# A transformer block on eight cores: second value weights in a place of their own, queries and keys eight heads ahead

**Trace summary.** How to read it: one execution, slowest core, us unless ns; L and a number is a source line. 1 busy time by engine, 2 the same in 40 slices (tenths; PEclk the granted TensorE clock), 3 DMA queues, 4 the chain that set the end, 5 groups by cost and what they waited for, 6 DMA issues and landing times.

```text
span 385.2 us, 6111 instructions; the slowest of 8 cores (370.4 to 385.2 us)
## 1 busy us (share of the span) xinstructions
PE 343.3 (89%) x2132; PEld 300.8 (78%) x2132; DVE 255.8 (66%) x468; ACT 209.2 (54%) x360; POOL 131.4 (34%) x115
## 2 busy tenths in 40 slices
PE   2899999499999999888887799799999999999991
PEld 1578878388898889777666587599999999999970
DVE  4595017457566567858577758699986776788354
ACT  2432026346475566657478743767875575575311
POOL 0758647165355353467494500400000000000003
PEclk9999999789999999999898989999999999999997
DMA  6940794846345165758758040699999998620003
GB/s 197 328 139 10 220 225 148 245 142 183 118 141 174 57 165 164 183 206 274 229 150 314 2 165 0 202 304 328 334 351 343 372 352 287 257 67 2 0 3 113
DMA packets 27132, 72.16 MB, mean 187 GB/s; under 512 B 5477, under 2 KB 10741, under 8 KB 24406
## 3 DMA queue, kind: packets, MB, share of 16 engines
q1 hardware_dynamic: 27098, 71.73, 58.3%
HBM read 64.38 MB, written 7.42 MB: 186 GB/s over the span
## 4 chain that ended last, share of the span: by engine, by line
PE 67%; DMA 7%; issue 7%; ACT 7%; DVE 7%; POOL 4%; SPq 0%; DVEq 0%; ACTq 0%; POOLq 0%
PE bank L599 22%; PE bank L438 11%; PE bank L634 11%; PE bank L414 9%; PE bank L560 4%; PE bank L541 3%; DMA w_raw<-in_w_qk 3%; DVE probs L969 2%; PE bank L533 2%; POOL wv_lo L1141 2%; PE bank L483 2%; ACT pt_hi L732 2%; DMA qk_dram<-qk_parts 2%; DMA k_stack<-qk_dram 1%; ACT probs L725 1%
## 5 line engine op out<-in xcount | busy, mean ns | idle before, releaser
L991 DVE TENSOR_TENSOR pt_lo<-bank,pt_hi 128x256 fp32r<-128x256 f32 x64 | 35.6, 558 | 39.0 <-ACT pt_hi L732 37.6
L1116 POOL TENSOR_TENSOR rstd<-var_eps,neg_half 128x1 f32<-128x1 f32 x10 | 5.5, 550 | 155.2 <-DVE var_eps L859 155.2
L725 ACT ACTIVATE probs<-probs,neg_max 128x256 f32<-128x256 f32 x64 | 38.1, 613 | 28.0 <-DVE neg_max L969 25.6
L935 DVE TENSOR_REDUCE w_max<-gu_raw 128x1 f32<-128x1024 int32 (+1 forms) x44 | 52.0, 1186 | 0.0
L599 PE MATMUL bank<-yt_hi,gu_hi 128*128 128x256 f32 (+1 forms) x352 | 49.1, 283 | 0.7 <-ACT yt_hi L761 0.7
L599 PE MATMUL bank<-yt_lo,gu_hi 128*128 128x256 f32 (+1 forms) x352 | 49.1, 283 | 0.0
L749 ACT ACTIVATE gu_hi<-gu_raw 128x1024 fp32r<-128x1024 int32 (+1 forms) x44 | 45.1, 1032 | 6.3 <-PE bank L483 3.1
L599 PEld LDWEIGHTS bank<-yt_hi,gu_hi 128*128 128x128 f32 (+1 forms) x352 | 46.2, 188 | 2.5 <-ACT yt_hi L761 1.0
L599 PEld LDWEIGHTS bank<-yt_lo,gu_hi 128*128 128x128 f32 (+1 forms) x352 | 45.1, 189 | 0.0
L969 DVE CUSTOM_DVE_ANT_0 probs<-bank,mask 128x256 f32<-128x256 f32 x64 | 33.1, 551 | 17.8 <-PE bank L533 17.5
L1148 POOL TENSOR_TENSOR w_lo<-w_raw,w_hi 128x1024 fp32r<-128x1024 f32 x16 | 39.3, 2456 | 1.3
(11 more groups left out here) (96 smaller groups left out, 677.1 us busy)
## 6 DMA issues: line engine op xcount, KB each, us to landing
gu_raw<-in_w_gu SPq DMA_DIRECT2D x21, 1024.0 KB, 11.3
wd_raw<-in_w_down SPq DMA_DIRECT2D x21, 512.0 KB, 12.9
w_raw<-in_w_qk SPq DMA_DIRECT2D x16, 512.0 KB, 5.5
k_stack<-qk_dram SPq DMA_DIRECT2D x24, 256.0 KB, 4.9
wv_raw<-in_w_v SPq DMA_DIRECT2D x8, 512.0 KB, 8.5
qk_dram<-qk_parts SPq DMA_DIRECT2D x16, 256.0 KB, 2.5
wo_raw<-in_w_out SPq DMA_DIRECT2D x8, 512.0 KB, 6.4
q_stack<-qk_dram SPq DMA_DIRECT2D x24, 128.0 KB
```

What stands on the lines that cost most here:

```text
L725: nc.scalar.activation(pr, pr, ACT.Exp, bias=neg_max[:, m % 2, i:i + 1], scale=-1.0).then_inc(exp_done, 1)
L935: nc.vector.tensor_reduce(top, src, AX.XY if w < 2 else AX.X, ALU.max, apply_absolute_value=True).then_inc(seen, 1)
L991: nc.vector.tensor_tensor(pt_lo[n % 2][at], tr_bank[i][:, 0:WIDTH[i]].rearrange("p (j q) -> p j q", q=P), pt_hi[n % 2][at].bitcast(F32), A ...
```

**Starting point.**

| | before |
|---|---|
| time, median of 3 runs | 389.38 us (388.25 to 390.56) |
| profiled execution | 387.04 us, span of its slowest core (core 6) 385.2 us |
| spans of the cores | 370.4 (core 2) to 385.2 us |
| PE, DVE, ACT, POOL busy on core 6 | 343.3, 255.8, 209.2, 131.4 us |

**Computes.**

```python
x = L0_attn_x                                    # (4, 512, 1024) float32
x = x + _layernorm(attention(_layernorm(x), w_qkv, b_qkv, w_out, b_out))
x = x + _layernorm(ffn(_layernorm(x), w_gate, s_gate, w_up, s_up, w_down, s_down))

def attention(x):                                # 32 heads of 32, causal, alibi
    q, k, v = split(x @ w_qkv.T + b_qkv)
    scores = q @ k.T / sqrt(32) + slopes[:, None] * arange(1 - S, 1)
    p = softmax(where(causal, scores, -1e9))
    return (p @ v) @ w_out.T + b_out
def ffn(x):                                      # weights are int32 in -127..127, inner size 2752
    g, u = (x @ w_gate.T) * s_gate, (x @ w_up.T) * s_up
    return ((silu(g) * u) @ w_down.T) * s_down
```

**Change tried.** The second half of the value weights is fetched to `wv2_raw`, at the address of `o_hi` and `o_lo` (the output tiles of attention, first written later), right after the constants and with no wait for the first value product. ACT splits its hi part and DVE its lo part ahead of the loop; before, POOL and DVE did that inside the loop. Queries and keys run 8 heads ahead: 12 matmuls more are done before step 0, items end at even steps, and each step with a new item first issues the load of later weights and then the stack transfers. The second value product takes 6 matmuls in each of steps 0 to 15. The loads of the output weights begin at step 18 in place of 16, and the output projection is filled in from step 24 in place of 25. The change of `late` concerns only a second pass of the feed-forward layer that runs for larger integer weights than these inputs have.

```diff
--- before.py
+++ after.py
@@ -32,15 +32,17 @@
 QK = 2 * PASSES * KC
 QK_STEP = QK // HPG
 ITEM_STEPS = HPG // 2
-QK_LEAD = 7
+QK_LEAD = 8
+PRE = QK_LEAD // ITEM_STEPS
 QK_DONE = HEADS - QK_LEAD
 VP = PASSES * KC
 VHEADS = HEADS // 2
-V2_FIRST, V2_STEP = HPG, 8
+V2_FIRST, V2_STEP = 0, 6
 LAST = HEADS + 3
 O_FIRST = QK_DONE
 WO_EARLY = 2
 BIAS_STEP = QK_DONE - 3
+WO_FIRST = QK_DONE - 6
 RING = 3
 IT = -(-INTER // P)
 IF = INTER // P
@@ -147,6 +149,7 @@
         o_hi = sb("o_hi", [P, KC, QW], F32R)
         o_lo = sb("o_lo", [P, KC, QW], F32R)
         x_in = [sb(f"x_in{t}", [P, DIM], F32, at=probs_at + 4 * KB * t) for t in range(TT)]
+        wv2_raw = sb("wv2_raw", [P, KC, N], F32, at=o_hi_at)
 
 
         wo_raw = sb("wo_raw", [P, KC, DIM], F32, at=wv_at)
@@ -195,6 +198,7 @@
         x_loaded = [sem(f"x_loaded{t}") for t in range(1, TT)]
         xn_ready, x_tr, xt_hi_ready, xt_lo_ready = sem("xn_ready"), sem("x_tr"), sem("xt_hi_ready"), sem("xt_lo_ready")
         wv_loaded = [sem(f"wv_loaded{k}") for k in range(KC // 2)]
+        wv2_loaded = [sem(f"wv2_loaded{k}") for k in range(KC // 2)]
         wv_hi_ready, wv_lo_ready = sem("wv_hi_ready"), [sem(f"wv_lo_ready{k}") for k in range(KC // 2)]
         v_done, v_hi_ready, v_lo_ready = sem("v_done"), sem("v_hi_ready"), sem("v_lo_ready")
         w_loaded = [sem(f"w_loaded{n}") for n in range(RING)]
@@ -259,11 +263,10 @@
                 wait(sp, qk_done, n - RING + 1)
                 sp.dma_start(w_raw[n % RING][:], w_qk[n // 2, n % 2]).then_inc(w_loaded[n % RING], 16)
 
-            def load_wv(half, first, last):
-
-                wait(sp, v_done, half * TT)
+            def load_wv(first, last):
+
                 for k in range(first, last):
-                    sp.dma_start(wv_raw[:, 2 * k:2 * k + 2, :], w_v[half, k]).then_inc(wv_loaded[k], 16)
+                    sp.dma_start(wv_raw[:, 2 * k:2 * k + 2, :], w_v[0, k]).then_inc(wv_loaded[k], 16)
 
             def stack(item):
 
@@ -291,11 +294,11 @@
             for n in range(OH):
                 sp.dma_start(x_in[0][:, n * N:(n + 1) * N], x[0:P, n * N:(n + 1) * N]).then_inc(x0_loaded[n], 16)
             sp.dma_start(ident[:], ident_in).then_inc(ident_loaded, 16)
-            load_wv(0, 0, KC // 2 - 1)
+            load_wv(0, KC // 2 - 1)
             for t in range(1, TT):
                 sp.dma_start(x_in[t][:], x[t * P:(t + 1) * P, :]).then_inc(x_loaded[t - 1], 16)
                 if t == 1:
-                    load_wv(0, KC // 2 - 1, KC // 2)
+                    load_wv(KC // 2 - 1, KC // 2)
             for n in range(RING):
                 load_wqk(n)
             sp.dma_start(bias_qk[:], b_qk).then_inc(c_in, 16)
@@ -305,26 +308,24 @@
             sp.dma_start(mask[:], mask_in).then_inc(c_in, 16)
             sp.dma_start(q_rows_dram, q_rows).then_inc(rows_in, 16)
             sp.dma_start(k_rows_dram, k_rows).then_inc(rows_in, 16)
+            for k in range(KC // 2):
+                sp.dma_start(wv2_raw[:, 2 * k:2 * k + 2, :], w_v[1, k]).then_inc(wv2_loaded[k], 16)
             sp.wait_ge(rows_in, 32)
             for b in range(2):
                 sp.dma_start(k_stack[b][3 * HD:3 * HD + 2, :, :].rearrange("p h t -> p (h t)").bitcast(F32),
                              k_rows_dram).then_inc(rows_k, 16)
-            for item in range(RING):
-                if item == RING - 1:
-                    load_wv(1, 0, KC // 4)
+            for item in range(PRE):
                 load_wqk(item + RING)
                 stack(item)
 
             for m in range(HEADS):
 
                 item = (m + QK_LEAD) // ITEM_STEPS - 1
-                if m % ITEM_STEPS == 1 and item < 2 * GROUPS:
-                    stack(item)
-                    if m == 1:
-                        load_wv(1, KC // 4, KC // 2)
+                if m > 0 and m % ITEM_STEPS == 0 and item < 2 * GROUPS:
                     if item + RING < 2 * GROUPS:
                         load_wqk(item + RING)
-                c = m - (V2_FIRST + TT * VP // V2_STEP)
+                    stack(item)
+                c = m - WO_FIRST
                 if 0 <= c < KC:
 
                     sp.wait_ge(v_done, 2 * TT)
@@ -640,17 +641,18 @@
                     mm.then_inc(down_done, len(tiles))
 
             def hidden_layer(run, low):
+                late = IT - (RAW - LAG if low else LATE)
                 for j in range(IT):
                     gate_up(run, j, low)
                     if j >= LAG:
                         down(run, 0, [j - LAG], low)
-                        if j - LAG < IT - LATE:
+                        if j - LAG < late:
                             down(run, 1, [j - LAG], low)
 
                 down(run, 0, range(IT - LAG, IT - 1), low)
-                down(run, 1, range(IT - LATE, IT - LATE + 2), low)
+                down(run, 1, range(late, late + 2), low)
                 down(run, 0, [IT - 1], low, True)
-                down(run, 1, range(IT - LATE + 2, IT), low, True)
+                down(run, 1, range(late + 2, IT), low, True)
 
             transpose_y(1)
             pe.wait_ge(yt_hi_ready, 2 * SLOTS)
@@ -667,6 +669,11 @@
             def split_wv(k):
                 act.wait_ge(wv_loaded[k], 16)
                 nc.scalar.activation(wv_hi[:, 2 * k:2 * k + 2, :], wv_raw[:, 2 * k:2 * k + 2, :], ACT.Copy).then_inc(wv_hi_ready, 1)
+
+            def split_second_wv(k):
+                act.wait_ge(wv2_loaded[k], 16)
+                act.wait_ge(v_done, TT)
+                nc.scalar.activation(wv_hi[:, 2 * k:2 * k + 2, :], wv2_raw[:, 2 * k:2 * k + 2, :], ACT.Copy).then_inc(wv_hi_ready, 1)
 
             def x_high(t, k):
                 act.wait_ge(x_tr, 2 * t + k + 1)
@@ -700,7 +707,10 @@
             for item in range(2):
                 queries_keys_out(item)
             values_high(0, TT - 1)
-            queries_keys_out(2)
+            for item in range(2, PRE):
+                for k in range(2):
+                    split_second_wv(2 * (item - 2) + k)
+                queries_keys_out(item)
 
             for m in range(LAST):
                 g, hh = divmod(m, HPG)
@@ -886,11 +896,12 @@
                 for k in range(2):
                     low_half(banks, hi, lo, t, k, ready, done)
 
-            def low_wv(k):
-
-                dve.wait_ge(wv_hi_ready, k + 1)
-                at = (slice(None), slice(2 * (k % (KC // 2)), 2 * (k % (KC // 2)) + 2), slice(None))
-                nc.vector.tensor_tensor(wv_lo[at], wv_raw[at], wv_hi[at].bitcast(F32), ALU.subtract).then_inc(wv_lo_ready[k % (KC // 2)], 1)
+            def low_wv(half, k):
+
+                dve.wait_ge(wv_hi_ready, half * KC // 2 + k + 1)
+                at = (slice(None), slice(2 * k, 2 * k + 2), slice(None))
+                src = (wv_raw, wv2_raw)[half]
+                nc.vector.tensor_tensor(wv_lo[at], src[at], wv_hi[at].bitcast(F32), ALU.subtract).then_inc(wv_lo_ready[k], 1)
 
             def values_low(half, t):
                 dve.wait_ge(v_hi_ready, half * TT + t + 1)
@@ -912,7 +923,7 @@
                 if t + 1 < TT:
                     normalize(x_in[t + 1], x_in[t + 1], norm, xn_ready)
                 if t == 0:
-                    low_wv(KC // 2 - 1)
+                    low_wv(0, KC // 2 - 1)
                     nc.vector.memset(v_st[1][:, :, :, 2, :].bitcast(F32), 1.0).then_inc(ones_ready, 1)
                 if t >= 1:
                     values_low(0, t - 1)
@@ -922,6 +933,8 @@
             dve.wait_ge(ones_ready, 2)
 
             dve.wait_ge(x_tr, 2 * TT)
+            for k in range(KC // 2):
+                low_wv(1, k)
 
             def look(run, j, w):
 
@@ -997,8 +1010,6 @@
                     normalize_outputs((m - 3) // HPG, 0)
                 if (m - 4) % HPG == HPG - 1 and m - 4 > 0:
                     normalize_outputs((m - 4) // HPG, 1)
-                if V2_FIRST - 2 <= m < V2_FIRST - 2 + KC // 2:
-                    low_wv(KC // 2 + m - (V2_FIRST - 2))
                 v = (m - V2_FIRST) * V2_STEP
                 if 0 <= v < TT * VP and (v + V2_STEP) % VP == 0:
                     values_low(1, v // VP)
@@ -1168,22 +1179,15 @@
             inverse_roots(2)
             for item in range(RING):
                 split_wqk(item)
-            for item in range(RING):
+            split_qk(0)
+            for item in range(1, PRE):
                 split_qk(item)
-                if item < RING - 1:
-                    split_wqk(RING + item)
+                split_wqk(RING + item - 1)
 
             for m in range(LAST):
                 g, hh = divmod(m, HPG)
-                for k in {0: (0, 1), 2: (2, 3)}.get(m, ()):
-
-                    pool.wait_ge(wv_loaded[k], 16 * 2)
-                    pool.wait_ge(v_done, TT)
-                    at = (slice(None), slice(2 * k, 2 * k + 2), slice(None))
-                    nc.gpsimd.tensor_scalar(wv_hi[at], wv_raw[at], 1.0, 1.0, ALU.mult, ALU.mult).then_inc(wv_hi_ready, 1)
-
                 item = (m + QK_LEAD) // ITEM_STEPS - 1
```

(4 more changed lines are left out.)

**After the run.** New time over old: 0.9635, so faster.

The changed kernel takes 374.49 us (median of 4 runs, 373.53 to 375.20) against 388.81 us for the kernel before: a ratio of 0.9635, 95% interval 0.9599 to 0.9671. That is 14.3 us, or 3.7%, where 380.0 us had been forecast: the right side, inside the range, but a gain half as large again as forecast.

A forecast was written before the change was run, and what follows sets the result against it. TensorE was taken as the bound, with only pauses to win: 6.4 + 4 + 1 = 11.4 us on a slow core, taken as 9.5, so 380.0 us from 389.4, range 374 to 386.

The forecast's parts named there:

- That nothing but pauses, and the low clock behind them, could be won: Whole kernel, bound by TensorE: the change leaves its matmuls as they are, so any gain must come from pauses.
- 6.4 us by step 16: Slowest core up to step 16: 9.2 us removed, less 2.8 us of key matmuls moved ahead of step 0.
- That spreading the value product over 16 steps is neutral in itself: Second value product in the loop: four value matmuls cost 0.93 us, and spreading them neither gains nor loses by itself.
- That value weights fetched among the stack transfers delay them: Before step 4: no longer fetching value weights between stack transfers is one reason counted for the 9.2 us removed.
- 4 of the 7 us of pauses and slow restart at steps 20 and 24: Steps 20 and 24: pauses of 1.34 and 3.63 us plus about 2 of slow restart; 4 us counted as gained.
- 1 us from step 24 on: From step 24, where steps wait on other engines: about half of the 2.8 us moved forward returns, entered as 1.
- The discount from 11.4 to 9.5 us: Whole kernel: gain cut because the fastest core (370.4 us) hardly has these pauses and the outcome is the slowest of eight.
- The danger that a later start of the loop would eat the gain: First half step held up by subtractions, split and transfer: start 6 us later, about 393 us; chance of slower 0.05.

**Why the prediction was right in direction and short in size.**

The main cause: TensorE paused at the starts of groups of four heads because the stacked keys had not landed, and the change takes these pauses away. On the slowest core before they were 9.8 us in three waits, plus stretches at half clock behind them; after, that core has none, with the same matmuls (busy 343.3 and 341.5 us on the slowest cores), and of the other cores two still wait, 0.4 and 0.9 us at the first step. The kernel gained 14.3 us, from 388.81 to 374.49. The core that hardly waited before (370.4 us) took 370.2 us after.

The pauses went in two ways. At step 24 the keys land sooner: at 166.7 to 169.9 us, where they had landed at 172.8 to 184.8. At step 4 they land at nearly the same time as before (median 71.2 us, before 72.3), and TensorE comes later, at 74.3 to 76.4 us, because value and key matmuls that stood behind this point now stand ahead of it. Early fetch keeps the keys from landing later still: with the longer lead but the value weights fetched among the key transfers they landed at 72.4 to 78.1 us, with both the longer lead and the early fetch, and the value product left where it was, at 69.6 to 73.9 us.

Each part taken back brings back waits and time: without the longer lead and the order of loads that goes with it 383.8 us, without the spread of the value product 379.4 us, with the early fetch only 383.9 us, and with the longer lead only 389.9 us.

Step by step:

- **That nothing but pauses, and the low clock behind them, could be won.** Right. TensorE's busy time is within 2 us of what it was, and the fastest core did not move.
- **6.4 us by step 16**, as 9.2 us of waits and slow clock removed, less 2.8 us of key matmuls moved ahead. Measured on that core: step 16 began at 139.6 instead of 145.9 us, 6.3 us sooner. The size is right; of its reasons, the later arrival of TensorE at step 4 did more than the earlier landing of the keys.
- **That spreading the value product over 16 steps is neutral in itself.** This step failed. On a core whose keys were in time it is nearly neutral: with the product put back on steps 4 to 15 three cores took 370.9 to 371.8 us, like the changed kernel, with 0.8 us of a wait for a weight split uncovered in step 1. But the other five waited 1.0 to 2.7 us at step 4, and the kernel took 379.4 us instead of 374.5. The 24 matmuls in steps 0 to 3 are cover: step 4 begins at 75.7 us on the median core instead of 70.6 to 70.9, and on those five cores the keys landed at 72.3 to 73.9 us. The prediction's sum had counted these matmuls among the reasons that the wait goes, and then gave the spread no worth of its own.
- **That value weights fetched among the stack transfers delay them.** Right, and shown by itself in the traces: with the early fetch, the longer lead and the value product left on steps 4 to 15, the same 2 MB fetched once more, for nobody, let the keys of step 4 land 3.3 us later on the median core (75.6 instead of 72.3 us), with waits up to 6.3 us there. The time rose from 379.4 to 383.9 us, a difference that its intervals just fail to resolve. A second cost had been missed: in the kernel with the longer lead alone, GpSimd waited 9.2 to 12.9 us for those weights with the split of query weights behind it, and TensorE waited 4.6 to 5.1 us for that split on every core. The two waits of step 4 together ate the whole gain (389.9 us).
- **4 of the 7 us of pauses and slow restart at steps 20 and 24.** Short. From step 16 to step 24 the slowest core gained 5.0 us.
- **1 us from step 24 on.** Short: 3.7 us. Step 24 has lost its 12 key matmuls and the restart at half clock, so that step 25 stood 14.5 us ahead; the following steps, in which the output projection now starts one step sooner, gave 2.1 us back by step 31, and the rest of the kernel won 2.6 us. In that rest the slowest core had waited 2.21 us for an output sum and run at a granted clock of 0.50 from 222.9 to 226.2 us; after, that wait is 0.56 us and the clock 1.00. Why these two went is not shown, and part of it may be chance: over the eight cores after, this last stretch takes anything from 165.7 to 168.0 us.
- **The discount from 11.4 to 9.5 us because the fastest core has little to gain.** Wrong in its logic. The time is the slowest core's. A fast core that does not move is a floor at 370.4 us, 14.8 us below the slowest; it takes nothing from the gain of the others until they reach it. They reached it: 370.2 to 373.0 us.
- **The danger that a later start of the loop would eat the gain.** It did not come: step 0 began 2.4 us later on that core, not 6, and the pauses behind it went.

Of the part with the longer lead, the eighth head itself was needed: with a lead of seven and all else changed the kernel took 380.3 us, waiting up to 5.0 us at step 24. The order of the queue mattered too, as a pair: with stack transfers ahead of the weight loads 375.1 us and with the output weights two steps sooner 375.9 us, neither resolved from the changed kernel, with both 379.9 us. The reason in the trace is one queue and one engine that keeps to its order: issued behind stack transfers and 512 KB output loads, the last key weights landed at 166.4 us instead of 152.4 on core 4, so that GpSimd waited 5.5 us to split them and TensorE 2.8 us for the split.

The parts do not add. By the ratios, the early fetch alone gave 3.8 us, the longer lead alone nothing, the two together 9.9 us, and with the spread 14.2 us. A wait removed early can carry TensorE sooner to the next transfer that is late: with fetch and spread but a lead of seven, step 16 came 5.4 us sooner than before on the median core, step 24 only 4.3 us sooner with waits up to 6.4 us there, and the kernel took 383.8 us.

**What to carry to other kernels.**

When cores that run the same program differ in span, read the waits of the fastest beside those of the slowest: the difference bounds what removing waits can bring if the fastest core has none, and here it was nearly all of it. A transfer that a step needs has three remedies, an earlier start, less traffic ahead of it in the queue, and work to cover it, and each may show no gain until the others are there; price a combination by where the next late transfer stands. Look up both times of each wait, when the data landed and when the engine came: a change can win by moving either. Work that is moved without becoming less is not neutral when it is moved in front of a wait.

**What the runs showed of the hardware.**

- With the early fetch and the longer lead, and the value product left on steps 4 to 15, a pause of 2.48 us was followed on one core by 4.1 us at a granted clock of 0.61, and one of 2.66 us on another core, in the same step of the same execution, by 1.00. The price of a wait of this length isn't fixed: 3.8 us lost by the end of that step in one case and 2.6 us in the other.
- In the one profile of the kernel with 2 MB of added traffic, the even cores took 380.7 to 382.0 us and the odd ones 373.5 to 376.4 us, with waits of 4.6 to 6.3 us and 0.7 to 3.4 us at step 4. Other executions of the same kernel break the pattern (core 3 took 384.5 us in one), and its cause is open.
